# Forty units of a head group's maxima moved in front of the experts, an early load of the spill turn count, and zero products at the way out

## The diff under test

Four edits. (1) `MAXIMA_AT` has handed out 504 units instead of 464 when group 1 ends: 40 units of group 3 and the first of its two neg parts stand in group 1 and not in group 2, and 72 units instead of 112 are left for group 2. (2) `SUMS_FROM` goes from 16 to 20: the additions of gathered results start four slots later. (3) `load_more` on ScalarE, TensorE and VectorE stands among the last round of the experts and not behind the spill. (4) TensorE gets two zero products ahead of `spill_down` and four behind it.

```diff
-MAXIMA_AT = ((-1, NS, 68), (0, CT, 176), (0, NS, 296), (1, NS, 464), (2, NS, 576))
-SUMS_FROM = 16
+MAXIMA_AT = ((-1, NS, 68), (0, CT, 176), (0, NS, 296), (1, NS, 504), (2, NS, 576))
+SUMS_FROM = 20
+EXIT_FILL = 4
...
                     if n == NG - 1:
+                        act.wait_ge(s_table, 2)
+                        more = load_more(act)
                         spill_tanh(0)
...
                 spill_result(0)
-                act.wait_ge(s_table, 2)
-                more = load_more(act)
                 loop_groups(act, more, spill_group)
...
-            def keep_busy(bank):
-                pe.matmul(ps[:, bank, :], zero_b[:, :], fill_b[:, :], start=True, stop=True)
+            def keep_busy(bank, times=1):
+                for _ in range(times):
+                    pe.matmul(ps[:, bank, :], zero_b[:, :], fill_b[:, :], start=True, stop=True)
...
                     if n == NG - 1:
                         spill_gate_up(0)
+                        more = load_more(pe)
...
+                keep_busy(GU_BANKS[0], 2)
                 spill_down(0)
-                more = load_more(pe)
+                keep_busy(GU_BANKS[0], EXIT_FILL)
                 loop_groups(pe, more, spill_group)
...
                     if n == NG - 1:
+                        more = load_more(dve)
                         spill_hidden(0)
...
                 spill_address(0)
-                more = load_more(dve)
                 loop_groups(dve, more, spill_group)
```

## What the kernel has to compute

```python
xn = _layernorm(x, axis=-1)
x = x + attention(xn) + experts(xn)

# attention: q, k, v for 16 heads of 16, rotary on q and k
scores = einsum('bhqk,bhsk->bhqs', q, k) / sqrt(16)      # causal
out = einsum('bhqs,bhsv->bqhv', softmax(scores), v) @ wo.T

# experts: 64 experts of width 96, the 8 best for each token
scores = softmax(xn @ gate_weight.T)
topk_w, topk_idx = top_k(scores, 8)
topk_w = topk_w / sum(topk_w)
y = sum_k topk_w[k] * (silu(xn @ w_gate[e_k]) * (xn @ w_up[e_k])) @ w_down[e_k]
```

## Where the time went without the edit

| what | value |
|---|---|
| median of 3 runs | 388.87 us (386.72 to 389.43) |
| the profiled execution, its own time | 389.33 us |
| its span, first to last instruction | 387.6 us |
| mean granted TensorE clock in the span | 0.952 |
| TensorE matmul busy | 354.1 us, 91% |
| VectorE busy | 266.3 us, 69% |
| ScalarE, GpSimd busy | 171.5 us and 169.5 us, 44% each |

### Its profile

One profiled execution on the slowest core, in us unless ns is written; L12 is line 12 of the kernel. 1 busy time (PEld: TensorE's weight loads), 2 busy tenths in 40 slices (PEclk: granted clock), 3 DMA queues, 4 the chain that ended last, 5 costly groups with the idle time before them and its releaser, 6 DMA issues.

```text
span 387.6 us, 7213 instructions
## 1 busy us (share of the span) xinstructions
PE 354.1 (91%) x2258; PEld 235.6 (61%) x2258; DVE 266.3 (69%) x654; ACT 171.5 (44%) x373; POOL 169.5 (44%) x195
## 2 busy tenths in 40 slices
PE   1999589998999999899999999999969989799983
PEld 1465245554456554789988899889956544345532
DVE  5798878878886787454776666777622698868722
ACT  5243562335555565343333433443323564453761
POOL 5655877777777000066655666656643000000000
PEclk9999988999999999999999999999995896859999
DMA  8036877779339570289998999899714733050011
GB/s 254 12 124 190 267 214 207 232 221 296 119 106 255 158 221 23 76 263 312 362 316 254 321 312 303 265 335 298 243 48 174 293 108 109 2 218 2 2 56 54
DMA packets 38904, 73.87 MB, mean 191 GB/s; under 512 B 7095, under 2 KB 25802, under 8 KB 37841
## 3 DMA queue, kind: packets, MB, share of 16 engines
q1 hardware_dynamic: 31344, 55.67, 45.7%
q0 software_dynamic: 6960, 17.32, 12.6%
q10 hardware_dynamic: 560, 0.41, 0.3%
HBM read 50.41 MB, written 25.05 MB: 195 GB/s over the span
## 4 chain that ended last, share of the span: by engine, by line
PE 79%; DVE 12%; issue 3%; ACT 1%; DMA 1%; POOL 1%; SPq 0%; DVEq 0%; ACTq 0%; POOLq 0%
PE ps L1112 19%; PE ps L1028 11%; PE ps L1000 10%; PE ps L1045 9%; PE ps L1121 7%; PE ps L1086 4%; DVE x_sb L1613 3%; PE ps L1009 3%; PE ps L1031 2%; PE ps L932 2%; PE ps L1004 2%; PE ps L1128 2%; DVE mx L1445 2%; DVE mx_low L1445 2%; DMA x_sb<-x 1%
## 5 line engine op out<-in xcount | busy, mean ns | idle before, releaser
L824 ACT ACTIVATE probs<-ps 128x512 f32<-128x512 f32 (+3 forms) x192 | 89.4, 492 | 96.5 <-PE ps L1031 67.3
L737 POOL DMA_INDIRECT rank_results<-work,dst x81 | 80.3, 991 | 88.4 <-DVE dst L1533 64.5
L1000 PE MATMUL ps<-kz,qz 96*128 96x512 f32 (+3 forms) x192 | 79.2, 450 | 7.1 <-DVE mx L1445 3.8
L1028 PE MATMUL ps<-qz,kz 128*128 128x512 f32 (+3 forms) x192 | 81.3, 450 | 3.4 <-issue 2.9
L732 POOL DMA_INDIRECT expert_rows<-rows,slot_i x64 | 61.7, 964 | 20.2 <-issue 19.2
L1445 DVE TENSOR_REDUCE mx<-ps 128x1 f32<-128x512 f32 (+3 forms) x88 | 54.3, 639 | 20.7 <-PE ps L1004 18.2
L1028 PEld LDWEIGHTS ps<-qz,kz 128*128 128x128 f32 x192 | 40.5, 213 | 38.6 <-ACT probs L824 23.0
L1445 DVE TENSOR_REDUCE mx_low<-ps 128x1 f32<-128x512 f32 x64 | 42.1, 687 | 18.0 <-PE ps L1000 16.7
L1000 PEld LDWEIGHTS ps<-kz,qz 96*128 96x128 f32 x192 | 40.2, 211 | 13.6 <-DVE mx L1445 5.7
L1045 PE MATMUL ps<-probs,v_aug 128*20 128x512 f32 (+3 forms) x384 | 43.8, 531 | 1.3 <-ACT probs L824 1.3
L836 ACT ACTIVATE work<-ps 96x320 f32<-96x320 f32 x32 | 13.9, 434 | 61.2 <-PE ps L1112 61.2
(11 more groups left out here) (184 smaller groups left out, 468.1 us busy)
## 6 DMA issues: line engine op xcount, KB each, us to landing
rows<-expert_rows SPq DMA_DIRECT2D x64, 136.0 KB
work<-rank_results SPq DMA_DIRECT2D x8, 1024.0 KB, 6.0
gate_up_first<-w_gu SPq DMA_DIRECT2D x8, 768.0 KB, 6.8
gate_up_second<-w_gu SPq DMA_DIRECT2D x8, 768.0 KB
qz<-qk_parts SPq DMA_DIRECT2D x16, 256.0 KB, 5.9
rows<-w_down SPq DMA_DIRECT2D x8, 384.0 KB
down_second<-w_down SPq DMA_DIRECT2D x8, 384.0 KB
rows<-expert_rows SPq DMA_DIRECT2D x68, 34.0 KB
```

Source lines behind the costliest of these rows:

```text
L737: pool.indirect_dma_start(yd[:, :], bass.IndirectOffsetOnAxis(ap=at, axis=0), source, None, bounds_check=N * K - 1, oob_is_err=False).then ...
L824: act.activation(probs[:, step % 2, j, lo % HALF:HALF], ps[:, B_BANKS[n % len(B_BANKS)], lo % HALF:HALF], ACT.Exp, scale=DK ** -0.5).then_ ...
L1000: last = pe.matmul(bank[:, n * width:(n + 1) * width], head_rows(qz, g, j, i, 96), kz[g % SLOTS][0:96, lo // HALF, j, 0:width], start=True ...
L1028: last = pe.matmul(bank[:, a:HALF], head_rows(kz, g, j, kt, P), qz[g % SLOTS][:, half, j, a:HALF], start=True, stop=True, skip_group_check ...
```

## Forecast, written ahead of the run

TensorE's work and clock bound nearly everywhere, VectorE in group 2's last third. Terms -0.8 + 3.6 - 9.9 + 1.0 = -6.1 took the profiled 389.33 to 383.2, median 382.8 us; range 378.5 to 391.0.

## Measured

The edit saved 1.3% of the run time.

| | before | changed |
|---|---|---|
| median, runs on the same chip | 387.80 us (386.26 to 389.43, 4 runs) | 382.94 us (381.56 to 384.90, 4 runs) |
| the profiled execution, its own time | 389.33 us | 381.56 us |
| its span | 387.6 us | 379.8 us |

The ratio is 0.987, with a 95% interval of 0.9822 to 0.9919. The two profiled executions lie at the high end of the one set and at the low end of the other, so their difference, 7.8 us, is larger than that of the medians, 4.9. A ratio leaves out executions that took over 1.5% longer than the shortest of their kernel; medians and ranges hold them all.

What follows compares the result with a forecast made beforehand.

Steps and rivals of the forecast that it cites:

- signs of being wrong: Group 1 growing by over 5 us, group 2 starting at half clock, or half clock in group 3's middle third.
- The load, -0.8: Gap between experts and group 2: moving the turn count's load out saves 0.8 us, between 0 and -0.8.
- The zero products, cost 0: Around the spill's product: six products cost nothing, shrink idle from 2.93 to some 1.2 us and hold group 2's starting clock.
- Rival B: Start of group 2: zero products do not hold the clock, first third 13.9 us, +2.8, total 385.6 us; chance 0.24.
- Forty units into group 1, +3.6: Group 1: forty units at TensorE's 0.090 us each add 3.6 us, bounds 0 and 6.5.
- it stays under TensorE: Group 1: VectorE, busy 32.2 of 43.1 us, stays below TensorE even with 6.5 us more.
- Rival C: Group 1: the forty units fit in for nothing, 3.6 us fall away, total 379.2 us; chance 0.13.
- reading of the weight loads' share as room: Group 1: weight loads busy 23.1 of 43.1 us would leave room for the units, making the sum 3.6 us lower.
- Group 2, -9.9: Group 2 without the units: thirds of 11.1, 9.85 and 15.5 us, 36.4 against 46.40, if the clock holds.
- Taking group 1's thirds as the price at full clock: Group 2's thirds priced from group 1's less units at 0.090 us; first third 13.50 less 26.7 units, 11.1 us.
- The gathers, +1.0: Group 3: late fifth tile holds the first third at 13.02 us; TensorE's wait may slow the middle third, +1.0 us.
- rival D: Group 3: late fifth tile starves TensorE, half clock until slot 35, 9.5 us in place of 1.0, total 391.3; chance 0.13.

Runs made afterwards that it cites:

- the load late: Changed kernel with TensorE's load of the turn count put back behind the spill and the four zero products; median 386.44 us, ratio 0.995 to the kernel before.
- the exit alone: Kernel before plus only the early load and six zero products, with 464 units and additions from slot 16 as before; median 381.69 us, ratio 0.9814.
- units alone: Kernel before with only the forty units moved and additions from slot 20, load and zero products unchanged; median 389.30 us, ratio 1.0025.
- the exit with the later neg: Kernel before plus early load and six zero products, last neg part made four slots into group 3; median 381.91 us, ratio 0.9841.
- gathers first: Changed kernel with the last neg part behind the fifth and sixth tile's gather on SyncE's queue; median 383.23 us, ratio 0.9874 to the kernel before.
- the kernel with the later neg: Changed kernel with fifth and sixth tile gathered ahead of the last neg part, that part made four slots into group 3; median 381.26 us, ratio 0.9846.
- four behind: Changed kernel without the two zero products in front of the spill's product, the four behind it kept; median 384.17 us, ratio 0.99 to the kernel before.
- exit with four: Kernel before plus the early load and only the four zero products behind the spill, 464 units and slot 16; median 383.57 us, ratio 0.9844.
- two in front alone: Changed kernel without the four zero products behind the spill's product, the two ahead kept; median 387.13 us, ratio 0.9987 to the kernel before.

## Afterwards

### Why the prediction came out right, and where its terms were off

The time forecast, 382.8 us, stands beside 382.94, and that it comes so close is in part luck. The forecast took 6.1 us off a median of 388.87; with a fourth run that median is 387.80, and the medians differ by 4.9 us, the profiled executions by 7.8. The mechanism of the exit was right. Three terms of the sum were mis-sized: group 2 gave 3.4 us more than forecast, while the units cost 1.5 more and group 3 with the end 0.4, so that the errors cancel in part. One of the prediction's own signs of being wrong came true: group 1 grew by over 5 us.

**The load, -0.8.** The stretch from the spill's product to the first score product went from 3.57 to 2.67 us, so 0.9. In its new place the load costs nothing that shows: from the end of group 1 to the spill's product it is 132.87 us, and was 132.83. But the term stood alone in the sum, and that was too simple: without the zero products the load brings nothing that the medians show, and with the load late the zero products keep the clock up only in part, which with the load itself makes 2.4 us.

**The zero products, cost 0.** Right: 2.70 us without and 2.67 with. The idle stretch was forecast at some 1.2 us and is 1.06. Rival B, that they do not hold the clock, is wrong; but its price, 2.8 us, was too small. The third without them takes 13.18 us, not far from B's 13.9; with them it takes 8.77 and not 11.1, so the price was 4.4.

**Forty units into group 1, +3.6.** Mis-sized: 43.10 to 48.22 us, +5.12, inside the bounds of 0 and 6.5 and nearer to VectorE's. In the first two thirds the price was as forecast: 11.1 more units each for 0.89 and 1.03 us, 0.080 and 0.093 us a unit. In the last third 17.8 units cost 3.20 us, 0.18 a unit. The step that failed is "it stays under TensorE", worked out from VectorE's 32.2 of 43.1 us over the whole group. In the last third alone VectorE was already busy 14.35 of 17.35 us. The chain that ended last, in that third, by line, before and in the changed kernel:

```profile
by line: PE ps L1045 28.7%; PE ps L1000 28.1%; PE ps L1028 25.4%; PE ps L1004 6.4%; DVE mx L1445 4.1%; ACT probs L824 3.5%; DVE att L1469 2.5%; issue 1.4%; DVEq L1475 0.2%; ACTq L823 0.1%
by line: PE ps L1001 28.9%; PE ps L1047 24.2%; PE ps L1030 18.9%; DVE mx L1449 9.3%; PE ps L1005 7.5%; DVE mx_low L1449 6.3%; ACT probs L825 2.9%; issue 1.5%; DVE mx L1453 0.9%; ACTq L824 0.1%
```

The reductions and the merge (L1449, L1453) hold 16.5% of 20.58 us, 3.4 us; before, the one line of them in the chain held 4.1% of 17.35, 0.7 us. VectorE's busy time over the whole group stayed under TensorE's even so, 38.52 of 48.22 us: that sum was right and did not decide. Rival C, that the units fit in for nothing, is wrong: group 1 paid. The prediction's reading of the weight loads' share as room isn't borne out here: in the first two thirds, where TensorE bounds, weight loads were busy 15.0 of 25.75 us before and each unit still cost 0.08 to 0.09 us. The Trainium skill (Trainium Kernel Development and Optimization, Performance Expectations) gives the busy share of weight loads as a good metric for how close a kernel is to roofline. In this case a share of 0.58 did not mean that more products fit in for nothing.

**Group 2, -9.9.** Mis-sized: -13.3. The middle third (9.85 forecast, 9.52 measured) and the last (15.5, 14.85) were near; the first was forecast at 11.1 and took 8.77. The step that failed is "Taking group 1's thirds as the price at full clock", for the first of them. That third holds work that group 2's does not. TensorE's groups by line, in the first third of group 1 of the kernel before:

```profile
L1000 PE MATMUL ps<-kz,qz 96*128 96x512 f32 (+3 forms) x19 | 7.1, 404 | 0.0
L1045 PE MATMUL ps<-probs,v_aug 128*20 128x512 f32 (+3 forms) x32 | 2.9, 440 | 0.0
```

and in the first third of group 2 of the changed kernel:

```profile
L1001 PE MATMUL ps<-kz,qz 96*128 96x512 f32 (+1 forms) x6 | 2.8, 459 | 0.0
L1047 PE MATMUL ps<-probs,v_aug 128*20 128x128 f32 (+2 forms) x24 | 1.9, 386 | 0.0
```

Behind the experts there are 24 value products, not 32: those of group 1's last step stand ahead of the experts, while the last step of group 0 reaches into group 1. The forecast took off the units and not these. Busy times of neighbouring products overlap (in the timeline above, the spill's product starts at 292.25 and takes 0.64 us, and the next starts at 292.82), so that these rows can't be added. But the exit alone has 31.1 units in that third and takes 10.14 us, the full change 20 and 8.77, so a unit, with the neg part that moves along, is worth 0.12 us there. At that price 26.7 units are 3.3 of the 4.7 us by which 8.77 lies below 13.50, where the forecast took 2.4. The 1.4 that are left I put down to the work that is not there; no run took it away by itself.

**Where the gain comes from.** The prediction did not split the -9.9 into clock and units, and its reader would think that the units matter. No run shows that they do: the exit alone gives 0.9814, the full change 0.987, units alone 1.0025. Units and slot 20 take 6.9 us out of group 2 and put 5.12 into group 1 and some 1.2 into the end. No run shows a gain from them; a small loss is possible, but the intervals overlap.

**The gathers, +1.0.** Group 3 with what follows grew from 50.3 to 51.8 us, so the size was near, but by luck, since the place was not the one named. The first third was held as forecast: VectorE waits 3.32 us (some 3 forecast), its first copy comes at 340.56, 11.9 us after the neg part (11.2 forecast), and the third takes 13.24 us against 13.02. The middle third ran at full clock in 14.00 us, so rival D is wrong. Some 1.2 us come at the end. The chain from 355.3 us on, by line, in the changed kernel:

```profile
by line: PE ps L1047 16.7%; DVE x_sb L1617 12.1%; PE ps L1030 10.2%; PE ps L1077 8.2%; PE ps L1240 8.2%; issue 6.0%; ACT probs L825 5.7%; DVE att L1473 3.5%; DVE x_sb L1644 2.8%; PE ps L1235 2.7%; PE ps L1056 2.6%; ACT att_raw L833 2.5%; AC
```

The additions (L1617) hold 12.1%, 3.0 us, of a stretch in which VectorE now has 8.25 us of work; with additions from slot 16 on (the exit with the later neg) it has 6.40 there, and the stretch takes 23.22 us. The order of the gathers makes no difference to it: with slot 20 it takes 24.53 us both with the gathers first (the kernel with the later neg) and with them behind the neg part (units alone). No run changed the slot by itself, but no maxima stand in this stretch in any kernel. Slot 20 pushed the last four additions into a third where TensorE's output products wait behind them, by TensorE's timeline at the same place, before and in the changed kernel:

```profile
367.72 0.60 PE L1075 MATMUL ps<-w_out_sb,rows 128*128 128x256 f32 x2
359.88 0.67 PE L1077 MATMUL ps<-w_out_sb,rows 128*128 128x256 f32 x2 [1.06 <-DVE rows L1488]
```

The prediction checked that the first addition comes late enough, and not where the last one ends.

**What stays open.** In the profiles of gathers first, four behind, the exit alone and exit with four the clock fell in the tail (0.87 to 0.93, 24.6 to 26.0 us for the last stretch), and in the others it did not (0.99 or 1.00). No experiment told why. It moves a stretch by up to 2.2 us (25.46 against 23.22 with slot 16), so it may be part of why executions of one kernel lie some 3 us apart.

### What to carry to other kernels

When an engine must cross a stretch in which it has nothing to do, look at the clock of the stage behind the gap, not only at the gap: here a load taken out of it and four products that nobody reads, which left 1.06 us idle of 2.93, were worth more than moving 40 of the 144 units of a group's maxima. Price work that is moved in the third where it lands, and for every engine that does a part of it, since a share over a whole group hid a VectorE with only 3 us to spare in the last third. When a series of steps starts later, follow it to where it ends.

### What the runs showed that was not expected

The clock behind the exit went with the idle time in front of the first score product, and with what ran before it. After 1.06 to 1.14 us idle behind the four zero products the first third of group 2 ran at 1.00; after 2.04 behind the same four at 0.83; after 2.06 to 2.93 us idle with no such product behind the spill at 0.61 to 0.62. That is the mean granted clock as a share of 2.4 GHz, between the two levels of 1.2 and 2.4; with 20 units in it the third took 8.7 to 8.8, 10.2 and 13.2 us. Products of a tile of zeros count for the clock: with nearly the same idle time, 2.04 and 2.08 us, the third ran at 0.83 behind the four (1.04 us, the load late) and at 0.61 without them (two in front alone).

With the forty units in place, the early load without the zero products gave 388.83 us, the zero products without the early load 386.44, and both 382.94: neither does alone what the two do together.
